# Ten row buffers instead of three in the expert stage, and each row gather issued ahead of the weight load

### What is the reference?

```python
x = layernorm(x + gla_attention(x))          # 4 heads, chunks of 64
x = layernorm(x + moe(x))                    # 8 experts, top 2 of 8, D = H = 1024

# moe, for every token and each of its two experts e with probability p:
h = gelu(xd @ w_in[e] + b_in[e])             # xd: the token's row of x
y = h @ w_out[e] + b_out[e]
out[token] += y * p
```

### What was edited?

There are ten row buffers instead of three, in the space of the attention output weights, so the first gathers wait for the last attention output product (`p_wo`) rather than for `p_g`. Four gathers instead of three are issued at the start. After that, each slot issues up to two gathers, until they are up to nine slots ahead, and one thereafter, and it issues them before the layer-1 weight load and not after it.

```diff
-        XG = [WORK[:, i * 1024:(i + 1) * 1024] for i in range(3)]
+        XG = [BIG[:, 55296 + i * 1024:55296 + (i + 1) * 1024] for i in range(10)]
...
-            e.wait_ge(s["p_g"], 4 * NT)
-            for j in range(3):
+            e.wait_ge(s["p_wo"], 2 * NT)
+            for j in range(4):
                 gather_x(j)
+            ahead = 4
             for lane in range(3):
                 e.wait_ge(s[f"c_pre{lane}"], 32)
                 load_win(lane)
...
                 e.wait_ge(s["v_hb"], j + 1)
+                while ahead < min(NS, 6 + 2 * j, j + 10):
+                    if ahead >= 10:
+                        e.wait_ge(s["p_mxt"], ahead - 9)
+                    gather_x(ahead)
+                    ahead += 1
                 if nxt:
                     load_win(nxt[0])
-                if j + 3 < NS:
-                    e.wait_ge(s["p_mxt"], j + 1)
-                    gather_x(j + 3)
                 e.wait_ge(s["v_y"], j + 1)
...
-                e.wait_ge(XGS[j % 3], 16 * (j // 3 + 1))
+                e.wait_ge(XGS[j % 10], 16 * (j // 10 + 1))
                 if j > 0:
                     e.wait_ge(s["v_mxt"], j)
-                tr8(T1, XG[j % 3], 0).then_inc(s["p_mxt"], 1)
+                tr8(T1, XG[j % 10], 0).then_inc(s["p_mxt"], 1)
```

More of the change, by code:

```diff
@@ L39 @@
         "v_disp", "p_mxt", "v_mxt", "p_h", "v_hb", "a_h", "p_ht", "a_ht", "p_y", "v_y",
-        "d_xg0", "d_xg1", "d_xg2", "d_ys0", "d_ys1",
+        "d_ys0", "d_ys1",
         "v_cr", "a_csq", "v_cvar", "a_crs", "v_cx"]
 XB = ["xb0", "xb1"] + ["xb2"] * 6 + ["xb8"] * 8
+SEMS += [f"d_xg{r}" for r in range(10)]
 SEMS += [f"d_wi{b}" for b in range(3)] + [f"d_wo{b}" for b in range(3)]
@@ L190, in build_nc @@
         OOUT = [s["o0_out"], s["o1_out"], s["o2_out"]]
-        XGS = [s["d_xg0"], s["d_xg1"], s["d_xg2"]]
+        XGS = [s[f"d_xg{r}"] for r in range(10)]
         YSS = [s["d_ys0"], s["d_ys1"]]
@@ L327, in gather_x @@
                 e.indirect_dma_start(
-                    out=XG[j % 3], out_offset=None, in_=xrow,
-                    in_offset=bass.IndirectOffsetOnAxis(ap=TK[:, CHUNK[j]:CHUNK[j] + 1], axis=0)).then_inc(XGS[j % 3], 16)
+                    out=XG[j % 10], out_offset=None, in_=xrow,
+                    in_offset=bass.IndirectOffsetOnAxis(ap=TK[:, CHUNK[j]:CHUNK[j] + 1], axis=0)).then_inc(XGS[j % 10], 16)
             e.wait_ge(s["v_disp"], 1)
```

### What did one profiled run look like?

How to read it: one execution, slowest core, us unless ns; L and a number is a source line. 1 busy time by engine, 2 the same in 40 slices (tenths; PEclk the granted TensorE clock), 3 DMA queues, 4 the chain that set the end, 5 groups by cost and what they waited for, 6 DMA issues and landing times.

```text
span 1211.8 us, 18833 instructions; the slowest of 8 cores (1198.5 to 1211.8 us)
## 1 busy us (share of the span) xinstructions
PE 954.3 (79%) x5698; PEld 485.4 (40%) x5698; DVE 577.2 (48%) x1402; ACT 415.9 (34%) x833; POOL 251.8 (21%) x293
## 2 busy tenths in 40 slices
PE   2248999999999999999999973599869987996200
PEld 1013445445444544454445431355435543542000
DVE  2004655655564565556555654234324432332487
ACT  1003454445444544453445350122212221221243
POOL 9000010110011011101110112333223331331462
PEclk9769999999999999999999996799989998998655
DMA  9999999999999999810000094122692257239485
GB/s 150 169 170 165 139 113 116 116 128 122 107 125 120 122 110 124 120 29 28 1 28 27 27 328 156 56 70 64 203 368 67 66 173 244 71 68 331 131 263 178
DMA packets 48912, 157.30 MB, mean 130 GB/s; under 512 B 13936, under 2 KB 14192, under 8 KB 46256
## 3 DMA queue, kind: packets, MB, share of 16 engines
q0 software_dynamic: 34272, 110.43, 53.1%
q1 hardware_dynamic: 14544, 45.67, 11.4%
HBM read 342.98 MB, written 60.56 MB: 333 GB/s over the span
## 4 chain that ended last, share of the span: by engine, by line
PE 65%; DMA 9%; POOL 6%; issue 5%; DVE 5%; DVEq 4%; ACT 3%; another core or an unknown queue 3%; ACTq 0%; POOLq 0%; SPq 0%
PE PA L404 26%; PE PA L511 6%; PE PC L701 5%; PE PD L702 5%; DMA WORK<-xrow,WORK 5%; PE T L367 4%; DMA BIG<-wk 3%; PE PA L679 3%; PE PA L677 2%; PE PB L677 2%; PE PB L679 2%; POOL WORK L305 2%; POOL WORK L306 2%; DVEq L1272 2%
## 5 line engine op out<-in xcount | busy, mean ns | idle before, releaser
L404 PE MATMUL PA<-BIG,WORK 128*128 128x512 bf16 x1536 | 363.0, 386 | 39.3 <-DMA BIG<-wv 18.2
L404 PEld LDWEIGHTS PA<-BIG,WORK 128*128 128x128 bf16 x1536 | 147.8, 100 | 203.9 <-issue 53.1
L304 POOL TENSOR_SCALAR WORK<-iota_s,pk 128x128 bf16<-128x128 bf16 x32 | 19.3, 604 | 656.2 <-DVE pk L1061 655.3
L511 PE MATMUL PA<-BIG,WORK 128*128 128x512 bf16 x512 | 132.4, 406 | 1.1 <-DVE BIG L1212 1.0
L701 PE MATMUL PC<-BIG,WORK 128*128 128x512 bf16 x312 | 121.8, 390 | 1.4 <-ACT WORK L874 1.4
L702 PE MATMUL PD<-BIG,WORK 128*128 128x512 bf16 x312 | 121.2, 388 | 0.0
L367 PE MATMUL T<-idbf_s,WORK 128*128 128x128 bf16 x880 | 69.7, 224 | 38.5 <-DMA WORK<-xrow,WORK 31.2
L870 ACT ACTIVATE WORK<-WORK 128x1024 bf16<-128x1024 f32 x39 | 41.2, 1057 | 161.0 <-DVE WORK L1246 157.2
L367 PEld LDWEIGHTS T<-idbf_s,WORK 128*128 128x128 bf16 x880 | 59.7, 100 | 66.0 <-issue 42.7
L321 POOL DMA_INDIRECT BIG<-wot,WORK x39 | 38.5, 988 | 206.9 <-DVE WORK L1261 201.5
L874 ACT ACTIVATE WORK<-T 128x1024 bf16<-128x1024 bf16 x39 | 39.9, 1023 | 106.8 <-PE T L367 106.8
(11 more groups left out here) (216 smaller groups left out, 1503.1 us busy)
## 6 DMA issues: line engine op xcount, KB each, us to landing
wit<-win POOLq DMA_DIRECT2D x8, 2048.0 KB, 307.6
wot<-wout POOLq DMA_DIRECT2D x8, 2048.0 KB, 322.3
yrow<-WORK SPq DMA_DIRECT2D x39, 256.0 KB
out<-BIG SPq DMA_DIRECT2D x16, 512.0 KB, 3.3
WORK<-x SPq DMA_DIRECT2D x15, 512.0 KB, 14.1
BIG<-wit SPq DMA_DIRECT2D x3, 2304.0 KB, 9.0
BIG<-wot SPq DMA_DIRECT2D x3, 2304.0 KB, 16.3
BIG<-wv POOLq DMA_DIRECT2D x1, 4096.0 KB, 55.5
```

What stands on the lines that cost most here:

```text
L404: i = e.matmul(dst, xfm[:, cs(c)], W[:, base + c * stride:base + c * stride + 512], start=(c == 0), stop=(c == 7))
L511: i = e.matmul(PAH[half], ogT[:, cs(cc)], W3[:, cc * 1024 + half * 512:cc * 1024 + half * 512 + 512], start=(cc == 0), stop=(cc == 15))
```

### What were the times without the change?

| what | value |
|---|---|
| time, median of 3 runs | 1219.3 us (1218.22 to 1219.87) |
| profiled execution, its own time | 1213.31 us |
| span of its slowest core (core 1) | 1211.8 us |
| PE busy | 954.3 us (79%) |
| POOL busy | 251.8 us (21%) |
| software DMA queue, packets and bytes | 34272, 110.43 MB |
| mean granted TensorE clock | 0.912 |

### What was predicted before the run?

TensorE sets the pace in the expert slots, except around expert changes, where it waits for token rows. Gains of 8.8 + 1.9 + 1.5 less 1.25 make 11 us, from 1219.3 to about 1208.5 us, range 1201 to 1217.

### Did it help?

The edit saved 0.8% of the run time.

The changed kernel takes 1208.8 us (median of 4 runs) where the kernel before took 1218.8 us beside it: ratio 0.992 (0.991 to 0.994). Run once more on another occasion the changed kernel took 1208.8 us again, but the kernel before 1214.6 us: ratio 0.995 (0.993 to 0.997). So the gain is 6 to 10 us, and the kernel before is what differed between the two occasions. Some executions of every kernel run longer with the cores of one die at a lower clock; the medians include them, the ratios leave them out, and of the one kernel that was profiled in such an execution only the undisturbed cores 0 and 1 are read.

A forecast was written before the change was run, and what follows sets the result against it.

The forecast's parts named there:

- rows leave the backlog, weights do not come sooner, and most of the wait turns into one for weights: Expert slots: of 31.2 us of row waits nearly all but the first go; the rest becomes waits for layer-1 weights.
- each saturated cluster gives back 4.4 us: Two clusters of expert changes: each gains half a slot (3.9 us) plus its transposes, not 13.2 or 10.3; together 8.8 us.
- The small wait outside the two: Row waits in the slots besides the two clusters and the first wait: about 1.9 us gained.
- 1.5 us from a higher clock: TensorE in the expert slots: shorter waits spare time at the lower clock, an estimated gain of 1.5 us.
- the fourth gather costs 1.25 us at the start: Ahead of the first layer-1 load: one more gather issue, 1.25 us, charged in full once.
- The strongest way to a slower kernel: Row waits turn wholly into weight waits; later loads add 1.25 us at start and per cluster: about 1223 us.

### Why was the prediction right, and where not?

The forecast was 1208.5 us (1201 to 1217) from 1219.3 us, and the time is 1208.8 us. The mechanism was right: rows come in time, and most of the wait for them turns into one for weights. That the total came so near is in part luck: one cluster was put too large, a term was added that the clusters already contain, and one cost was not in it.

**The main cause.** The kernel before lost time at expert changes because the token rows of a slot were gathered behind weight loads of 2.36 MB each, of which several stood in the queue at once (the slowest core moved 16.05 MB in the 50 us from 855 to 905 us, of which 13.9 MB were weights, nearly six loads). Rows gathered up to nine slots ahead are issued before that backlog forms. The lead is what does it: ten buffers with the old order alone took 1208.2 us against 1219.1 us (ratio 0.991), while the new order alone with three buffers took 1221.1 us (1.002). With reloads that move no data, the waits for rows in the slots of the kernel before vanished too. In the changed kernel they are gone, on the slowest core from 25.4 us (31.2 less the first one, 5.8) to none.

Not separated is whether the rows were late by their place in that queue or because the DMA engines were full. Both may count: in the changed kernel the stores of 256 KB that SyncE issues to a queue of its own took 9.8 us in the median to land in the first cluster (855 to 905 us), and 2.1 us in that of the whole run. Rows gathered through a queue without weights were not tried.

The Trainium skill, "DMA: Bandwidth & Descriptors", section "Two DMAs through the same engine are not ordered", says that descriptors in one queue of one DMA engine start in order though they may complete otherwise. The trace fits this: a gather directly behind a layer-1 load landed 17.4 us after its issue, and one directly behind a layer-2 load 20.7 us; on core 0 of the changed kernel a gather issued 1.4 us after a layer-2 load also landed 1.0 us after it (859.94 and 860.95 us). The same page, section "Rules for kernel authors", advises to issue a transfer early and wait for it late, and gives the fixed setup cost as what is hidden; here it was the wait behind weights that was hidden, which gave 0.991, and a change of place in the queue gave nothing.

**Step: rows leave the backlog, weights do not come sooner, and most of the wait turns into one for weights.** Right. Waits for layer-1 weights on the slowest core rose from 10.2 to 30.2 us, and a load in the first cluster still landed 24.0 us after its issue, with the DMA engines busy 0.99 of the time or more.

**Step: each saturated cluster gives back 4.4 us, the time by which TensorE wants rows before it wants the weights.** Right for the first cluster, too large for the second on the core it was read from. On core 1 the delay of the first cluster fell by 4.3 us (17.6 to 13.3) and of the second by 2.7 (14.2 to 11.5); on core 0 by 3.8 and 5.5. The small wait outside the two was put at 1.9 in full; it lay in the third cluster, which gave 2.0 on core 1 and 1.0 on core 0, and there layer-1 weights were the main wait already (10.2 us on core 1).

**Step: 1.5 us from a higher clock.** The size was right, and the step failed in adding the term. The busy time of TensorE's matmuls over the slots of core 1 fell by 1.5 us (319.3 to 317.8), but the 4.3 and 2.7 us contain it, as delays of whole slots. Clusters, small wait and clock were summed to 12.2 us; core 1 gained 9.0 and core 0 10.3.

**Step: the fourth gather costs 1.25 us at the start.** The kernel's time doesn't show it: with three gathers at the start and all else as changed it took 1208.2 us (ratio 0.995), no different from the changed kernel on another occasion (0.995). The traces do: from the first gather to the first layer-2 product the eight cores took 23.0 us in the mean with three, and 24.3 and 24.9 us with four, so the term was of the right size or a little small.

**Left out: a gather costs the weights behind it.** The prediction named it only as the way to a slower kernel and at 1.25 us a cluster. One gather more in each slot, read by nobody, made the changed kernel 1.5% slower, by 6 to 7 us per cluster in the mean on cores 0 and 1. So a long lead may do a second thing besides saving rows from the backlog: it takes gathers out of late clusters. With a lead of four slots no wait for rows was left but the first, but the kernel took 1211.6 us where that of nine beside it took 1208.8, and the third cluster's delay was 17.1 us instead of 15.1. That gathers have ended by then is not shown to be the reason. It fits core 0, where gathers of the shorter lead fall in the third cluster (20.9 us instead of 17.2), and core 1, where none does (16.8 us with both leads), but not core 3, where none does either (11.2 instead of 7.8), nor the second cluster, where both leads issue one gather per slot and four is still 1.7 us worse. What the lead beyond four brings stays open in its cause. The strongest way to a slower kernel, all of the wait coming back and more, did not happen: the delays of cores 0 and 1 fell by 10.3 and 9.0 us.

**Size of the gain.** The forecast of 11 us is near the 10 us of the first comparison and above the 6 us of the second, in which the kernel before took 1214.6 us. The forecast was worked out from the waits of core 1 alone, and core 1 gave less: 9.0 us in its slots, less 1.1 us in slot 0. The kernel's time is that of whichever core is last, and before the change that varied. Where the kernel before took 1219.1 us, its last core was 2, 5 or 6 in 8 of the 11 executions that the ratio counts, and core 1 spanned 1212.6 us in the mean; with ten buffers and the old order, core 1 was last in all four and spanned 1206.4 us. So core 1 gained 6.2 us there, and the kernel some 10. On the later occasion core 1 was last in 7 of 12 executions of the kernel before, and it gained 5.5 us (1211.6 to 1206.1), the kernel 6. A change that helps the other cores more than the last one gains extra as long as they are sometimes last. The occasions were different chips; why the kernel before is slower on one of them (mean span of all cores 1209.6 against 1206.4 us) stays open.

### What carries over to other kernels?

When a small transfer is late behind large ones in the same queue, ask how many large ones stand there at once: moving it past one of them gave nothing here, issuing it before the backlog forms gave the whole gain. Before counting a removed wait as time, look at what is wanted next from the same queue and when; with the queue full, the gap between the two wants (4.4 us) was near the gain of one cluster (4.3 us) and above that of the next (2.7 us) on core 1, where the waits removed were 13.2 and 10.3 us. And read it on the cores that set the time, of which there may be several: the mean core gained 14 us in the slots, the two that were last afterwards 9 to 10.

### What was not expected of the hardware?

A gather of 0.26 MB among weight loads costs more than its bytes. In the windows above the engines moved some 430 GB/s, at which 0.26 MB is 0.6 us, and one issue to the next on POOL is 1.25 us; yet one more gather per slot delayed each cluster by 4 to 9 us, and a comparable weight load by 5.5 us (24.0 to 29.5). Core 1 issued five extra gathers from 855 to 905 us, around its first cluster: 3 us by their bytes, 9 us by bytes and issue together, and that cluster's delay rose by 7.5 us. Which of the two, or what else, makes the price is not shown.

Two cores seem to slow each other's loads. If the spans of two cores begin together, then in the changed kernel, from 880 to 885 us, core 0 moved 312 GB/s and core 1 329 GB/s, both with DMA engines busy 0.97 or more; from 890 to 905 us core 0 had little to move (53 to 79 GB/s), and core 1 moved 419 to 435. The first clusters of these two cores overlap in time (first weights at 844.9 and 869.0 us). Nothing was run to test it.

The start of the slots takes 22 to 26 us from the first gather to the first layer-2 product, in the same kernel on different cores, mostly near one end or the other. With three gathers at the start 23 of 32 profiled cores were near the low end, with four 7 of 56. In 23 us of it, core 0 of the kernel before without reloads had a granted clock of 0.71 and of the changed one 0.57. So the number of gathers at the start tips it; what decides on a single core is open.
